# A hypergraph stage turned round: hyperedges on the partitions instead of features

## The chip, the cores and the metric

One Trainium2 chip, all 8 cores. Each core computes one of the 8 batch entries on its own, with no traffic between the cores. The time is device microseconds of the slowest core. The cores are two dies of four (cores 0 to 3, cores 4 to 7).

## What is computed

x is 8 x 1024 nodes x 64 features. Four graph layers follow each other, each as x = layernorm(x + layer(x)): an adaptive graph convolution, a two-step diffusion, an attention with 8 heads and an output head, and the hypergraph attention. Only the last is changed. With N = 1024 nodes, E = 64 hyperedges, F = 64 features, cut to what matters:

```
h     = x @ W                                        # node rows, n x f
alpha = softmax over nodes of leaky(h @ a_node) under the mask H.T     # e x n
agg   = alpha @ h                                    # e x f
beta  = sigmoid(h @ a_gn per node + agg @ a_ge per edge)               # e x n
he    = elu(beta[e,n] * h[n,f] + (1 - beta[e,n]) * agg[e,f])           # e x n x f
c     = softmax over e of score(elu(agg)) under the mask H             # n x e
g     = sum over e of c[n,e] * he[e,n,f]             # n x f
industry = (adj / deg) @ (x @ W_ind)
out   = mix of industry and g by a softmax of tanh(. @ fcW + fcb) @ av
```

The cube e x n x f has 4,194,304 elements a core, and each goes through a gate, an exponential and a weighting. Both kernels rewrite the argument of elu as w + agg with w = (h - agg) * beta. With r = relu(-w - agg) it is elu(y) = y - 1 + (r + exp(-r)), so the sum g falls into a sum over c * (r + exp(-r)) plus terms that small matmuls give ("closed" and "hsum").

## The kernel before, in words

Everything is written by hand as one instruction stream an engine, ordered by semaphores. `hypergraph_attention` (L849 to L1284) is one block.

**Layout of the cube.** Features lie on the partitions, twice (128 = 2 edges x 64 features), and nodes along the free axis (1024). A step handles two hyperedges, so there are EP = 32 steps, each over tiles of 128x1024. For step e:
- TensorE spreads two rows of beta over the partitions, `spread` (L982): a matmul of the constant `pick` with `beta_s`, two halves of 512 columns into a PSUM tile, and likewise two rows of the coefficients c from `c_s`. The two PSUM tiles `wide0` and `wide1` are shared by both kinds in turn (`fetches`, L897).
- VectorE makes w = (hT - agg) * beta rows, `gated` (L1198), three steps ahead (LEAD = 3). hT is in SBUF, agg is a scalar a partition.
- ScalarE makes r = relu(-w - agg) and exp(-r) (L1100, L1102), in three buffers each.
- GpSimd adds them, u = r + exp(-r) (L1148), in two buffers. The last step's add is VectorE's (L1256).
- VectorE multiplies u with the c rows, p (L1264), in two buffers.
- TensorE adds p over the two edges with `fold` into `pair`, `add_up` (L995), accumulating over all steps.

The rows are spread in float32r, a rounded format. So that nothing is lost, beta and c are held as a rounded upper part on partitions 0 to 63 and a rest on 64 to 127 (`beta_s`, `c_s`; L1187 to L1196, L1109, L1228), and `pick` adds the two.

**Ahead of the loop** stand: mask and fill of the node softmax on VectorE (L1154, L1158); x transposed; h; the alpha softmax (L1161 to L1168); agg; beta_tanh on ScalarE (L1088), beta; the edge scores, the softmax c (L1211 to L1224), transposing c to edge-major in `spare` (L1043), its split. GpSimd casts `pick` (L1135).

**Beside the loop**, `other_work` on TensorE (L1004) and VectorE (L1231) does the industry branch and the closed terms at fixed steps: IND, CLOSED, HSUM, IND_TANH, IND_ROWS, IND_SCORES = 1, 3, 4, 7, 10, 14. The eight chunks of the neighbour messages (`message_chunks`, L920) fill TensorE between the parts of the start. After the loop, g is mixed with the industry branch (L1059 to L1071, L1269 to L1284), then the last layer norm runs and the output is stored.

## Time and profile before

| | us |
|---|---|
| median of 3 runs (507.2 to 508.36) | 508.22 |
| the profiled execution, its time | 510.25 |
| its span on the slowest core (core 4) | 508.2 |
| the hypergraph block, first to last instruction | about 375 to 500 |
| last layer norm and store | 500 to the end |

The spans of the cores are 503.6 to 508.2 us, at granted TensorE clocks of 0.967 to 0.983. Over the span, TensorE is busy 89%, VectorE 75%, ScalarE 56%, GpSimd 18%. These are averages over four layers; the rows below are of the last one. Times in them count from the span's start, "idle before" is how long the engine stood still ahead of an instruction, and the name behind the arrow is what ended the wait. DVE is VectorE, ACT ScalarE, POOL GpSimd, PE TensorE's matmuls. L and a number is the line of the kernel before.

### The profile page before, as it was taken

Reading aid. Unit: us, or ns where it says so; the run is one execution under the profiler, and the core shown is the slowest. Engines: PE = TensorE matmul, PEld = TensorE weight load, DVE = VectorE, ACT = ScalarE, POOL = GpSimd, SP = SyncE. Lnnn points to the kernel's source line nnn. Section 1 sums busy time; section 2 is a strip of 40 time slices with the busy share of each in tenths; the row PEclk is TensorE's granted clock in tenths of the full one; section 3 lists DMA queues with packets and bytes.
Section 4 is the critical chain, followed back from the end, with each engine's and each line's share of the span. In section 5 each row is a group of like instructions: output and inputs, shape, how many; then the busy total and the mean of one; then the engine's idle time right before and its main releaser. Section 6 shows DMA issues by size and latency. Waiting matters only on the chain. (4 is left out here: it accounts for less than half of the span.)

```text
span 508.2 us, 6978 instructions; the slowest of 8 cores (503.6 to 508.2 us)
## 1 busy us (share of the span) xinstructions
PE 449.8 (89%) x2668; PEld 230.9 (45%) x2668; DVE 382.8 (75%) x518; ACT 282.7 (56%) x433; POOL 90.3 (18%) x52
## 2 busy tenths in 40 slices
PE   4899899779999999999999998976878789999981
PEld 1444655345545555555555454734643432343321
DVE  0008876699998888898989887179465798979975
ACT  1000111368767777777777767427433595978932
POOL 1000000000000010100000010100031287879940
PEclk9999999999999999999999999999979899989996
DMA  7978400400000000000000000000022000000000
GB/s 227 255 123 253 149 6 1 166 0 2 0 2 1 0 1 1 1 2 1 0 1 1 1 2 0 3 0 0 3 63 103 1 0 0 2 0 2 0 0 21
DMA packets 13616, 17.72 MB, mean 35 GB/s; under 512 B 8960, under 2 KB 10240, under 8 KB 13456
## 3 DMA queue, kind: packets, MB, share of 16 engines
q1 hardware_dynamic: 13584, 17.28, 12.5%
q8 instruction: 21, 0.34, 0.3%
q14 instruction: 11, 0.09, 0.1%
HBM read 17.02 MB, written 0.26 MB: 34 GB/s over the span
## 5 line engine op out<-in xcount | busy, mean ns | idle before, releaser
L647 ACT ACTIVATE l_probs<-l_probs,l_neg_max 128x1024 f32<-128x1024 f32 x72 | 82.9, 1151 | 33.4 <-DVE l_neg_max L735 33.4
L723 DVE TENSOR_TENSOR l_scaled_scores<-wide,adj_rows 128x1024 f32<-128x1024 f32 x72 | 87.8, 1219 | 11.0 <-PE wide L472 10.2
L658 ACT ACTIVATE l_probs_t<-pair 128x512 f32<-128x512 f32 x144 | 77.8, 593 | 25.9 <-PE pair L484 25.7
L484 PE MATMUL pair<-ident,l_probs 128*128 128x128 f32 x576 | 78.0, 279 | 13.1 <-ACT l_probs_t L658 8.7
L735 DVE CUSTOM_DVE_ANT_0 l_probs<-l_scaled_scores,l_probs 128x1024 f32<-128x1024 f32 x72 | 87.5, 1215 | 0.1
L484 PEld LDWEIGHTS pair<-ident,l_probs 128*128 128x128 f32 x576 | 61.7, 140 | 53.2 <-ACT l_probs L647 35.0
L472 PE MATMUL wide<-l_keys,l_xt 64*128 64x512 f32 x256 | 72.0, 641 | 0.2 <-DVE l_scaled_scores L723 0.2
L497 PE MATMUL spare<-l_probs_t,xn 128*64 128x256 f32 x480 | 65.1, 392 | 0.0
L730 DVE TENSOR_SCALAR l_probs<-l_scaled_scores 128x1024 f32<-128x1024 f32 x72 | 52.9, 735 | 8.0 <-PE pair L484 7.6
L497 PEld LDWEIGHTS spare<-l_probs_t,xn 128*64 128x64 f32 x480 | 29.1, 136 | 44.1 <-issue 30.1
L1203 DVE SCALAR_TENSOR_TENSOR adj_rows<-l_hT,l_agg_e,wide 128x1024 f32<-128x1024 f32 x32 | 40.8, 1278 | 3.9 <-PE wide L992 3.1
L1100 ACT ACTIVATE adj_rows<-adj_rows,l_nagg_e 128x1024 f32<-128x1024 f32 x32 | 36.7, 1146 | 9.7 <-DVE adj_rows L1203 8.9
L826 POOL TENSOR_TENSOR l_h2t<-l_h2t,l_mix_part 128x512 f32<-128x512 f32 x6 | 7.7, 1276 | 161.2 <-ACT l_mix_part L682 161.2
L364 ACT ACT_TABLE_LOAD x4 | 5.1, 1283 | 47.0 <-PEq L90 35.1
L1148 POOL TENSOR_TENSOR adj_rows<-adj_rows,l_leaky 128x1024 f32<-128x1024 f32 x11 | 26.7, 2428 | 10.6 <-ACT l_leaky L1102 8.0
L992 PE MATMUL wide<-l_beta_s,l_pick 128*128 128x512 f32 x64 | 23.5, 453 | 3.5 <-DVE adj_rows L1203 2.7
L992 PE MATMUL wide<-l_c_s,l_pick 128*128 128x512 f32 x64 | 23.4, 446 | 3.6 <-DVE adj_rows L1203 1.3
L472 PEld LDWEIGHTS wide<-l_keys,l_xt 64*128 64x128 f32 x256 | 19.3, 185 | 15.6 <-issue 13.2
L1148 POOL TENSOR_TENSOR adj_rows<-adj_rows,l_masked 128x1024 f32<-128x1024 f32 x10 | 23.9, 2389 | 7.4 <-ACT l_masked L1102 5.9
L1148 POOL TENSOR_TENSOR adj_rows<-adj_rows,l_alphaT 128x1024 f32<-128x1024 f32 x10 | 23.9, 2391 | 4.3 <-DVE l_beta_tanh L1264 1.4
L992 PEld LDWEIGHTS wide<-l_beta_s,l_pick 128*128 128x128 f32 x64 | 9.9, 192 | 28.2 <-DVE adj_rows L1203 22.1
L1264 DVE TENSOR_TENSOR l_weighted<-adj_rows,wide 128x1024 f32<-128x1024 f32 x16 | 19.4, 1215 | 1.4 <-issue 0.9
(281 smaller groups left out, 572.9 us busy)
## 6 DMA issues: line engine op xcount, KB each, us to landing
adjT<-in_adjT SPq DMA_DIRECT2D x8, 512.0 KB, 9.8
adj_rows<-in_adj SPq DMA_DIRECT2D x8, 512.0 KB, 9.8
adjT_early<-in_adjT SPq DMA_DIRECT2D x1, 2048.0 KB, 10.1
l_adjT_late<-in_adjT SPq DMA_DIRECT2D x1, 2048.0 KB, 10.3
l_w_raw<-in_weight SPq DMA_DIRECT2D x2, 768.0 KB, 18.4
l_whT<-in_WhT SPq DMA_DIRECT2D x2, 256.0 KB, 19.8
l_wh<-in_Wh SPq DMA_DIRECT2D x2, 256.0 KB, 5.4
l_maskT<-in_HT SPq DMA_DIRECT2D x2, 256.0 KB, 4.4
```

What stands on the lines that cost most here:

```text
L472: last = nc.tensor.matmul(half_of(k.wide[q % 2], h), a.xt[tile_of(h), c % 2, (c // 2) * P:(c // 2 + 1) * P], keys(i)[tile_of(h), :], start ...
L484: last = nc.tensor.transpose(k.pair[:, mc * P:(mc + 1) * P], a.probs[q % 3][:, mc * P:(mc + 1) * P], k.ident[:, :])
L497: last = nc.tensor.matmul(ctx_bank(n)[tile_of(t), g * 2 * P:(g + 1) * 2 * P], values(block), a.probs_t[g][:, block, t * 2 * P:(t + 1) * 2 ...
L647: nc.scalar.activation(a.probs[q % 3][:, :], a.probs[q % 3][:, :], ACT.Exp, bias=a.neg_max[:, col:col + 1], scale=-1.0, accum_out=a.sums[: ...
L658: nc.scalar.activation(a.probs_t[n % 2][:, h * G:(h + 1) * G, turned_columns(c)], turned_block[:, h * G:(h + 1) * G, :], ACT.Copy).then_in ...
L723: nc.vector.tensor_tensor(by_parity(a.scaled_scores[q % 2][:, :]), by_parity(k.wide[q % 2][:, :]), adj_by_parity(q % NC), ALU.mult).then_i ...
L730: nc.vector.tensor_scalar(a.probs[q % 3][:, :], a.scaled_scores[q % 2][:, :], 0.0, MASKED, ALU.is_equal, ALU.mult).then_inc(filled, 1)
L735: nc.vector.tensor_tensor_reduce(out=a.probs[q % 3][:, :], in0=a.scaled_scores[q % 2][:, :], in1=a.probs[q % 3][:, :], scale=-1.0, scalar= ...
L992: last = nc.tensor.matmul(half(rows_of[kind, e], h), both, half(src, h), start=True, stop=True)
L1100: nc.scalar.activation(r_t[e % 3], w_t[e % 3], ACT.Relu, bias=nagg_e[:, e:e + 1], scale=-1.0).then_inc(r_done, 1)
L1148: nc.gpsimd.tensor_tensor(u_t[e % 2], r_t[e % 3], e_t[e % 3], ALU.add).then_inc(u_done, 1)
L1203: nc.vector.scalar_tensor_tensor(out=w_t[e % 3], in0=hT[:, :], scalar=agg_e[:, e:e + 1], in1=rows_of["beta", e][:, :], op0=ALU.subtract, o ...
```

## The change

Hyperedges now lie on the partitions, twice (128 = 2 features x 64 edges), and a step handles two features, so there are FP = 32 steps over tiles of the same 128x1024. What was a row (beta, c) now has the shape of the tile and stays: beta in SBUF, c in PSUM (`spare`, now also called `c_of_nodes`). What was resident (h) is now spread: two rows of h a step, in alternating `wide` tiles. agg for two features is a scalar a partition (`agg_f`).

- h is held as rounded upper part and rest in `h_s` (ScalarE copy ahead of that of hT, VectorE subtraction `h_split` before the reciprocal; the alpha transposes wait for it). The splits of beta and c are gone, as are GpSimd's two halves of beta. VectorE makes both halves of `beta`.
- `mask` and `fill` are made by GpSimd behind the pick casts; three small memsets make `ones_at` ahead of them. The adding matmul's stationary operand is a window of `ones_at` that puts the two sums into rows i and i + 32 of the output, instead of `fold`.
- `gated(0)` stands ahead of the score product, `gated(1)` ahead of the node sum, `gated(2)` behind `coef`. Message chunks 3 to 6 stand behind spreads 1 and 2.
- u has three buffers instead of two. The last exponential is written to `wide1` in PSUM, and VectorE's last add reads it there.
- As `spare` holds c for good, all small results of the industry branch share one PSUM bank (`shared_bank`, the right half of `pair`), so ind_tanh is made in two halves, and the steps of `other_work` are 1, 3, 4, (7, 10), 13, 17. It stands ahead of add_up in the step.

```diff
@@ TensorE
+                rows_of = lambda i: k.wide[(i + 1) % 2]
...
+                def spread(i):
+                    if i == 0:
+                        pe.wait_ge(pick_ready, 1)
+                        pe.wait_ge(half_age_ready, 1)
+                    elif i == 1:
+                        pe.wait_ge(tanh_e_ready, 1)
+                        pe.wait_ge(pick_ready, PICKS)
+                    else:
+                        pe.wait_ge(w_done, i - 1)
+                    both = pick[:, i, :, :].rearrange("p j e -> p (j e)")
+                    for h in range(2):
+                        last = nc.tensor.matmul(half(rows_of(i), h), both, half(h_s, h), start=True, stop=True)
+                    last.then_inc(h_rows, 1)
+                def add_up(i):
+                    pe.wait_ge(p_done, i + 1)
+                    if i == 0:
+                        pe.wait_ge(messages_read, 1)
+                        pe.wait_ge(ones_ready, 3)
+                    for t in range(2):
+                        last = nc.tensor.matmul(pair[tile_of(t), 0:H2], ones_at[:, FP - 1 - i:FP - 1 - i + F], half(p_t[i % 2], t), start=i == 0, stop=i == LAST)
+                    last.then_inc(summed, 1)
...
+                    elif i == IND_SCORES:
+                        pe.wait_ge(ind_rows_ready, 1)
+                        for c in range(NC):
+                            last = nc.tensor.matmul(shared_bank[:, c:c + 1], ind_tanh[:, place(c):place(c) + P], w.cols[:, 1:2], start=True, stop=True)
...
                 spread(1)
+                message_chunks(range(3, 4))
+                spread(2)
+                message_chunks(range(4, 7))
                 pe.wait_ge(coef_ready, 1)
+                pe.wait_ge(beta_tanh_ready, 2)
...
                 message_chunks(range(7, 8)).then_inc(messages_in_psum, 1)
-                for e in range(EP):
-                    spread(fetches.index(("c", e)))
-                    if e >= 1:
-                        add_up(e - 1)
-                    if e + LEAD + 1 < EP:
-                        spread(fetches.index(("beta", e + LEAD + 1)))
-                    other_work(e)
-                add_up(EP - 1)
+                for i in range(FP):
+                    if i + LEAD < FP:
+                        spread(i + LEAD)
+                    other_work(i)
+                    if i >= 1:
+                        add_up(i - 1)
+                add_up(LAST)
@@ ScalarE
                 act.wait_ge(h_in_psum, 1)
+                nc.scalar.activation(h_s[:, :], k.wide[0][:, :], ACT.Copy).then_inc(h_hi, 1)
                 nc.scalar.activation(hT[:, :], k.wide[0][:, :], ACT.Copy).then_inc(hT_ready, 1)
...
+                    nc.scalar.activation(k.wide[1][:, :] if i == LAST else e_t[i % 3], r_t[i % 3], ACT.Exp, scale=-1.0).then_inc(e_done, 1)
+                act.wait_ge(agg_cols, 2)
+                exponential(0)
                 act.wait_ge(coef_step, 4)
                 nc.scalar.activation(lg[:, :, :], lg[:, :, :], ACT.Exp).then_inc(coef_exp, 1)
...
                 exponential(1)
+                act.wait_ge(c_in_psum, 1)
+                nc.scalar.activation(c_and_cbeta[0:F, :], c_of_nodes[0:F, :], ACT.Copy).then_inc(c_copied, 1)
+                exponential(2)
@@ GpSimd
+                nc.gpsimd.memset(ones_at[:, :], 0.0).then_inc(ones_ready, 1)
+                for j in range(2):
+                    pool.wait_ge(ones_ready, 1 + j)
+                    nc.gpsimd.memset(ones_at[tile_of(j), (j + 1) * FP - 1:(j + 1) * FP], 1.0).then_inc(ones_ready, 1)
...
+                nc.gpsimd.tensor_scalar(mask[:, :, :], w.h_rows[:, :, :], 0.0, None, ALU.is_gt).then_inc(mask_step, 1)
+                pool.wait_ge(mask_step, 1)
+                nc.gpsimd.tensor_scalar(fill[:, :, :], mask[:, :, :], -1.0, -NEG, ALU.add, ALU.mult).then_inc(mask_step, 1)
+                for i in range(LAST):
+                    pool.wait_ge(e_done, i + 1)
+                    if i >= 3:
+                        pool.wait_ge(p_done, i - 2)
+                    nc.gpsimd.tensor_tensor(u_t[i % 3], r_t[i % 3], e_t[i % 3], ALU.add).then_inc(u_done, 1)
@@ VectorE
+                dve.wait_ge(h_hi, 1)
+                dve.wait_ge(hT_ready, 1)
+                nc.vector.tensor_tensor(h_s[E:P, :], k.wide[0][E:P, :], f32(h_s[E:P, :]), ALU.subtract).then_inc(h_split, 1)
...
+                def gated(i):
+                    dve.wait_ge(h_rows, i + 1)
+                    if i >= 3:
+                        dve.wait_ge(r_done, i - 2)
+                    nc.vector.scalar_tensor_tensor(out=w_t[i % 3], in0=rows_of(i)[:, :], scalar=agg_f[:, i:i + 1], in1=beta[:, :],
                                                    op0=ALU.subtract, op1=ALU.mult).then_inc(w_done, 1)
...
+                dve.wait_ge(c_in_psum, 1)
+                dve.wait_ge(c_copied, 1)
+                for i in range(FP):
+                    if i + LEAD < FP:
+                        gated(i + LEAD)
+                    if i == FP - 2:
+                        dve.wait_ge(e_done, FP)
+                        dve.wait_ge(p_done, FP - 3)
+                        nc.vector.tensor_tensor(u_t[LAST % 3], r_t[LAST % 3], k.wide[1][:, :], ALU.add).then_inc(last_u_done, 1)
+                    if i == FP - 1:
                         dve.wait_ge(last_u_done, 1)
                     else:
+                        dve.wait_ge(u_done, i + 1)
+                    if i >= 2:
+                        dve.wait_ge(summed, i - 1)
+                    nc.vector.tensor_tensor(p_t[i % 2], u_t[i % 3], c_of_nodes[:, :], ALU.mult).then_inc(p_done, 1)
+                    other_work(i)
```

## Rows read from the trace of the kernel before

**Rows 1.** VectorE's groups, 404.9 to 492 us: count | busy, mean ns | idle before, releasers.

```profile
L1203 DVE SCALAR_TENSOR_TENSOR adj_rows<-l_hT,l_agg_e,wide 128x1024 f32<-128x1024 f32 x30 | 38.3, 1278 | 3.9 <-PE wide L992 3.1
L1264 DVE TENSOR_TENSOR l_weighted<-adj_rows,wide 128x1024 f32<-128x1024 f32 x16 | 19.4, 1215 | 1.4 <-issue 0.9 <-PE wide L992 0.4
L1264 DVE TENSOR_TENSOR l_beta_tanh<-adj_rows,wide 128x1024 f32<-128x1024 f32 x16 | 19.4, 1214 | 0.7 <-PE wide L992 0.5 <-issue 0.2
```

**Rows 2.** Timeline of two late steps: start, duration, engine, line, operands, idle before.

```profile
474.86 1.21 DVE L1264 TENSOR_TENSOR l_beta_tanh<-adj_rows,wide 128x1024 f32<-128x1024 f32 x1
...
476.02 1.28 DVE L1203 SCALAR_TENSOR_TENSOR adj_rows<-l_hT,l_agg_e,wide 128x1024 f32<-128x1024 f32 x1
...
476.21 2.40 POOL L1148 TENSOR_TENSOR adj_rows<-adj_rows,l_alphaT 128x1024 f32<-128x1024 f32 x1
...
477.22 1.22 DVE L1264 TENSOR_TENSOR l_weighted<-adj_rows,wide 128x1024 f32<-128x1024 f32 x1
...
477.80 0.73 PE L992 MATMUL wide<-l_beta_s,l_pick 128*128 128x512 f32 x2
...
478.57 1.28 DVE L1203 SCALAR_TENSOR_TENSOR adj_rows<-l_hT,l_agg_e,wide 128x1024 f32<-128x1024 f32 x1
478.58 2.40 POOL L1148 TENSOR_TENSOR adj_rows<-adj_rows,l_leaky 128x1024 f32<-128x1024 f32 x1
```

**Rows 3.** Timeline around the node scores.

```profile
448.37 1.84 PE L1031 MATMUL spare<-l_cols,l_ind_tanh 128*128 128x1 f32 x16
...
450.83 1.98 PE L1001 MATMUL pair<-l_beta_tanh,fold 128*64 128x512 f32 x4
...
452.74 1.22 PE L992 MATMUL wide<-l_beta_s,l_pick 128*128 128x512 f32 x2
...
454.00 1.28 DVE L1203 SCALAR_TENSOR_TENSOR adj_rows<-l_hT,l_agg_e,wide 128x1024 f32<-128x1024 f32 x1 [1.78 <-PE wide L992]
```

**Rows 4.** A stretch: length, busy PE, PEld, DVE, ACT, POOL; clock, DMA, GB/s.

```profile
447.00:457.00 10.00, 9.01 (x38) 4.65 (x36) 7.29 (x8) 6.64 (x7) 6.97 (x4) 0.83 0.00 0
```

**Rows 5.** Timeline of the stage's tail.

```profile
486.04 2.38 POOL L1148 TENSOR_TENSOR adj_rows<-adj_rows,l_leaky 128x1024 f32<-128x1024 f32 x1
...
487.25 2.25 DVE L1256 TENSOR_TENSOR adj_rows<-adj_rows,l_masked 128x1024 f32<-128x1024 f32 x1
...
492.94 0.69 DVE L1269 TENSOR_TENSOR l_messages<-l_hsum,pair 128x512 f32<-128x512 f32 x1 [1.18 <-PE pair L1001]
```

**Rows 6.** Timeline of the stage's start.

```profile
375.13 4.37 POOL L1135 CAST l_pick<-fold 128x1024 fp32r<-128x1024 f32 x4 [52.72 <-POOLq L349]
...
375.57 0.87 DVE L1154 TENSOR_SCALAR l_mask<-l_h_rows 128x512 f32<-128x512 f32 x1
...
376.36 0.41 DVE L1156 COPY l_xt<-wide 128x256 f32<-128x256 f32 x1
...
380.29 1.22 DVE L1163 SCALAR_TENSOR_TENSOR l_leaky<-l_masked 128x1024 f32<-128x1024 f32 x1
...
382.82 1.15 ACT L1080 ACTIVATE l_alpha<-l_masked,l_neg_max 128x1024 f32<-128x1024 f32 x1 [1.05 <-DVE l_neg_max L1165]
```

**Rows 7.** Timeline ahead of the coefficients.

```profile
392.35 1.29 DVE L1196 TENSOR_TENSOR l_beta_s<-l_beta,l_beta_s 64x512 fp32r<-64x512 f32 x2
```

**Rows 8.** Timeline from the coefficients to the first weighted product.

```profile
399.34 3.60 PE L1043 MATMUL spare<-ident,l_coef 128*64 128x128 f32 x32 [2.51 <-DVE l_coef L1224]
...
404.00 1.08 PE L929 MATMUL pair<-l_adjT_late,xn 128*64 128x512 f32 x4
...
407.34 1.21 DVE L1264 TENSOR_TENSOR l_beta_tanh<-adj_rows,wide 128x1024 f32<-128x1024 f32 x1
```

**Rows 9.** Timeline, a product of VectorE beside GpSimd's add.

```profile
414.49 0.69 DVE L1237 TENSOR_TENSOR l_ind<-spare,rdeg_halves 128x512 f32<-128x512 f32 x1
...
414.75 2.39 POOL L1148 TENSOR_TENSOR adj_rows<-adj_rows,l_masked 128x1024 f32<-128x1024 f32 x1
```

**Rows 10.** A stretch of the attention before this stage, columns as in rows 4.

```profile
336.20:339.60 3.40, 2.26 (x8) 0.60 (x8) 3.40 (x5) 0.41 (x1) 0.00 (x0) 1.00 0.00 0
```

More of the change, by code:

```diff
@@ L973, in _ @@
+                spread(0)
                 pe.wait_ge(he_ready, 1)
@@ L976, in _ @@
                 nc.tensor.matmul(pair[:, AGG], alpha_x[:, :], w.w_raw[:, 0, 0:F], start=True, stop=True).then_inc(agg_in_psum, 1)
+                pe.wait_ge(closed_ready, 2)
                 pe.wait_ge(tanh_e_ready, 1)
-                pe.wait_ge(closed_ready, 2)
                 nc.tensor.matmul(pair[:, SCORES], w.cols[:, 1:2].broadcast_to([P, P]), tanh_e[:, :], start=True, stop=True).then_inc(scores_in_psum, 1)
-                message_chunks(range(4, 5))
-                def spread(f):
-                    kind, e = fetches[f]
-                    if f >= 2:
-                        before, e2 = fetches[f - 2]
-                        pe.wait_ge(w_done if before == "beta" else p_done, e2 + 1)
-                    src = beta_s if kind == "beta" else c_s
-                    both = pick[:, e, :, :].rearrange("p j f -> p (j f)")
-                    for h in range(2):
-                        last = nc.tensor.matmul(half(rows_of[kind, e], h), both, half(src, h), start=True, stop=True)
-                    last.then_inc(beta_rows if kind == "beta" else c_rows, 1)
@@ L1044, in _ @@
-                last.then_inc(cT_in_psum, 1)
-                spread(2)
-                spread(3)
+                        last = nc.tensor.matmul(c_of_nodes[tile_of(t), place(c):place(c) + P], coef[:, c, :], k.ident[:, :], start=True, stop=True)
+                last.then_inc(c_in_psum, 1)
                 message_chunks(range(7, 8)).then_inc(messages_in_psum, 1)
-                pe.wait_ge(c_split, 2)
-                for e in range(EP):
-                    spread(fetches.index(("c", e)))
-                    if e >= 1:
-                        add_up(e - 1)
-                    if e + LEAD + 1 < EP:
-                        spread(fetches.index(("beta", e + LEAD + 1)))
-                    other_work(e)
```

249 lines of the change are left out of this document (96 added, 153 removed).

## The prediction, made before the result was known

> **What bounds the kernel now.** The chain that ended last lies in the final normalisation alone (its first piece starts at 500.09 us), so it says nothing of the loop. I read instead the groups of instructions, then the timeline, then the stretches.
>
> The groups [rows 1] show what VectorE does in the 32 steps: one gated product (L1203) of 1.28 us and one weighted product (L1264) of 1.21 us a step. Ahead of them it idles 3.9 + 1.4 + 0.7 = 6.0 us, and the first of these idles ends mostly with TensorE's spreading matmuls. VectorE is the bound, and it is held up by a little.
>
> The timeline of two late steps [rows 2] shows the beat. From product to gate is 476.02 - 474.86 = 1.16 us and from gate to product 477.22 - 476.02 = 1.20, so a step could take 2.36. The next gate starts only at 478.57, 1.35 after the product at 477.22, because the beta rows for it were still being spread (477.80 + 0.73 = 478.53). GpSimd's adds follow each other at 478.58 - 476.21 = 2.37 us. So two engines could run at 2.36 to 2.37 a step, and this one takes 478.57 - 476.02 = 2.55; every other step has that extra 0.15 to 0.19, so two take about 4.91 and one 2.46.
>
> The one large hole is at the node scores [rows 3]: 16 one-column matmuls (448.37, 1.84 us), then the adding matmuls take 1.98 us at the lower level of the clock and the spreading of two half rows 1.22 instead of 0.73; the gate at 454.00 has waited 1.78. In this stretch of 10 us VectorE is busy 7.29 and the granted clock is 0.83 [rows 4]: 2.7 of the 6.0 us of idle time are here.
>
> At the tail GpSimd's last add ends at 488.42, while VectorE's own add for the last step (L1256, both inputs in SBUF) starts at 487.25 and takes 2.25 us [rows 5]; a product of the same size takes 1.21. It stood 1.04 us behind GpSimd. Then 492.94 is where the sum g begins.
>
> **The change part by part.** Sums are made against the profiled execution: 510.25 us, span 508.2; the median of the three runs shown is 508.22, so I subtract the same gain from that.
>
> *The loop.* Both kernels have 32 steps, with one gated product, one rectifier, one exponential, one GpSimd add and one weighted product of 128x1024 each. Hence no vector work goes. What goes is one of two spreads a step: 2 matmuls of 0.73 us together, on an engine that spends 0.73 + 0.73 + about 1.08 (a four-record product [rows 8]) = 2.54 a step and will spend 1.81 of 2.36. Beta is resident in SBUF, the coefficients in PSUM, and GpSimd gets a third sum buffer. The spread for step i+3 now waits only for the gate two steps back, so the PE wait ahead of a gate should vanish outside the scores: after a product ends at T, adding takes until T+1.1, spreading until T+1.83, and the gate that needs it comes at T+2.36. Cover: 0.5 us.
>
> At the scores that cover is too small. The 1.84 us of small matmuls stand ahead of add_up and of the next spread, so both come late: at full clock by about 0.7 us, at the lower level, where adding costs 1.98 and spreading 1.22 as in rows 3, by about 2.1. I take 2.1, as the one-column matmuls stay what they are. I leave 0.5 us for what I can't place (the first steps, where ScalarE's queue is late). So of 6.0 us idle, 3.4 go.
>
> The last exponential is written to PSUM and VectorE's own add reads it from there. Between 1.21 (like a product with one PSUM input [rows 1]) and 2.25 (as now [rows 5]) I take 1.21: gain 1.0. Writing an exponential to PSUM instead of SBUF occurs once; at worst it costs a few tenths. Loop and tail together: 3.4 + 1.0 = -4.4, from 492.94 - 407.34 = 85.6 us to 81.2.
>
> *The start.* Mask and fill leave VectorE. The first (L1154, 0.87 us) holds the copy of x transposed until 376.36; ScalarE's half is done about when it would be without it, so 0.3 us are gained [rows 6]. They go to GpSimd, behind three small memsets (about 0.5 us with their waits) and the pick casts (4.37 for 4 of 128x1024, so 0.55 for 512 columns; by L1148 at 2.39 for 1024 columns 1.2 each). GpSimd is then busy until 381.2 to 382.5 instead of 379.5, and the two VectorE instructions with both inputs in SBUF, L1163 at 380.29 and its successor, fall into that. By the 1.04 us of rows 5 each could lose up to 1.0. I take +0.6 in all, between 0 and +1.8. The Trainium skill (SBUF — State Buffer, "SBUF: two separate sides") says that GpSimd and a VectorE instruction with two SBUF inputs take an exclusive lock, and the loser stands still for the whole of the other's instruction; by that, 487.25 + 2.25 is GpSimd's end at 488.42 and 1.08 more, and the trace agrees; it would put the loss here at 0.6 to 1.2 us.
>
> New here are a second ScalarE copy of h (rounded), ahead of the old one, and VectorE's subtraction for its lower half, 64x1024. ScalarE idles 1.05 us before its exponential at 382.82 [rows 6], which an added pass over 128x1024 (that exponential itself takes 1.15) just about fills; the subtraction takes the place where VectorE waits for that exponential. I take +0.1; if neither is hidden, 1.0 each, so 0 to +2. The first spread falls where message chunk 3 was, nothing.
>
> *Before the coefficients.* The two beta corrections (1.29 us) right ahead of the score product (L1211) [rows 7] go, and a gate (1.28) takes their place ahead of it. But the gate can begin sooner, as the half of beta that waited behind GpSimd now doesn't; -0.5, between 0 and -0.8. The gate moves with it, so the first exponential is early and no longer waits behind that of the coefficients.
>
> *From the coefficients to the first product* [rows 8]. The 32 transposing records take 3.60 us from 399.34, so end at 402.94; then come c rounded by ScalarE, VectorE's correction of the lower half, two gates and the first product at 407.34: 4.4 us. After the change: the last message chunk 1.08, spread 3 with 0.73, one gate 1.28, which makes 3.1 after the transposes; the ScalarE copy of c (about 1.0) is covered by the first two. Gain 1.3. It costs nothing more where VectorE waits for that copy, as the spread is later. If the transposes ran at full clock (TensorE idles less ahead of them), up to 1.4 more, which I don't count.
>
> Sum of the start: -0.3 + 0.6 + 0.1 - 0.5 - 1.3 = -1.4. All: -1.4 - 4.4 = -5.8, so 510.25 becomes 504.4, and 508.22 becomes 502.4.
>
> One operand changes place: the gate read hT from SBUF and the spread rows from PSUM, and now reads rows from PSUM first and beta from SBUF second. If that made it collide with GpSimd, a gate would cost up to 2.25. The product L1237 has just these places (PSUM first, SBUF second), started at 414.49 beside GpSimd adds, one of which starts at 414.75 and keeps its 2.39, and took 0.69 for 512 columns [rows 9]. I take 0.
>
> **Rivals.**
>
> *B, the beat is set by hand-overs, not by the spreading.* GpSimd at 2.37 has no reserve against VectorE at 2.36, and both could keep slipping to 2.46. For it: GpSimd starts at 476.21, right after the product ended. Against it: the third sum buffer frees just this. Then only 0.6 us of the idle time goes, with the tail's 1.0: 1.4 + 1.6 = 3.0 gained, 505.2.
>
> *C, slower: TensorE's clock.* It loses 0.73 us of work a step and pauses 0.55 in every step. If it were granted 1.2 GHz in the loop, a step costs 1.22 + 1.98 = 3.2 us [rows 3], 0.84 over 2.36, and TensorE becomes the bound. From 7 such steps of 32 on the gain of 5.8 is gone. With half of the steps it is 16 x 0.84 = 13.4 less 5.8: 7.6 slower, 515.8. For it: the clock did drop once in the loop, after the small matmuls. Against it: it stood at 1.00 over a stretch with only 8 matmul records and 2.26 us busy of 3.4 [rows 10]; the changed loop has 6 records in 2.36, so 8.6 in 3.4. And a slow TensorE is a busy one, which brings the clock back. The Trainium skill (TensorE: Matmul & The Clock Gate, "A second HAM failure mode: psum-queue depth-cycling") reports a kernel in which small pauses between groups of matmuls made the clock swing between its levels; that would be this rival, and rows 10 speak against it here.
>
> *D, no gain.* The start's savings are eaten by the GpSimd collisions (+1.8) and the rounded h (+2), and the loop is as in B: 0.3 + 0.5 + 1.3 + 1.6 - 3.8 = -0.1, so 508.3.
>
> *E, more:* no hole at the scores (2.1) and fast transposes (1.4): 498.9.
>
> **Chances.** Forecast 0.56, B 0.19, E 0.12, C 0.07, D 0.06. The forecast itself spans 500 to 504.5. The range goes from 498.8 (E) to 506.2 (B with half of D's losses). What this kernel's measurement can tell from no change is about 0.3%, 1.5 us. Faster: forecast, B and E, 0.87; same 0.05; slower 0.08.
>
> **What would show it.** Right: no VectorE idle ahead of gates outside the scores; start-to-start of gates 2.36 to 2.38; first product to g about 81 us; the first product 1.4 us earlier in the stage. The step of the collisions shows in L1163's successor lasting over 1.3 us. B shows as 2.46 between gates with VectorE released by GpSimd. C shows as a granted clock well under 1.00 and spreads of 1.2 us in the loop. What would make it wrong: a gate that lasts over 1.4 us, or products that wait for GpSimd.

## The result, and the profile after

The changed kernel takes 503.28 us (median of 10 runs, from 502.37 up), the one before 508.29 (10 runs beside them, 506.41 to 510.14). The ratio is 0.9896, with a 95% interval of 0.9879 to 0.9914: 5.3 us faster, 4.4 to 6.2. In some executions here the cores of one die run at a lower clock and take some per cent longer (522.74 is one), and every ratio leaves those out. 502.4 was predicted.

The profiled execution of the changed kernel took 502.6 us, its span is 500.5 us (core 5; the eight cores lie between 495.8 and 500.5). The pair of profiles, 510.25 and 502.6, shows 7.7 us, more than the runs do, because the profiled execution of before was 2 us above its own median and that of the changed kernel 0.7 below. The sizes are read from the stage lengths of all eight cores of each profile, taken from the start times of VectorE's instructions (medians over the cores, us):

| Stretch of the stage | before | after |
| --- | --- | --- |
| stage start to masked product | 3.84 | 2.42 |
| to half_age | 9.42 | 10.33 (core 3: 11.76) |
| to the score product | 4.92 | 4.47 |
| to the coefficients | 4.92 | 4.91 |
| to the first weighted product | 8.37 | 5.68 |
| to the sum g | 85.65 | 81.62 (cores 3, 6, 7: 78.3 to 78.6) |
| to the end (last layer norm) | 11.30 | 11.30 |

These lengths come from the same two executions and hold the same surplus: from the first row to the last it is 127.9 us before and 120.7 after, 7.2 apart, where the runs show 5.3. Part of the surplus lies in the loop. In the kernel before it took 84.1 us on cores 2 and 6, where the clock did not fall at the scores (1.00 from 447 to 457 us), and 85.6 to 87.7 on the others. In the last two kernels of this document, whose loop is the one of before, the medians are 84.8 and 84.4. So the loop's gain is 2.5 to 4.0 us, by how often the clock falls in the kernel before. On its five longer cores the loop of the changed kernel varies little, 81.6 to 81.9.

**VectorE in the loop.** Its groups from 402 to 484 us of the changed kernel, in the columns of [rows 1]:

```profile
L1202 DVE SCALAR_TENSOR_TENSOR adj_rows<-wide,l_agg_f,l_beta 128x1024 f32<-128x1024 f32 x29 | 37.1, 1280 | 3.8 <-PE wide L984 3.8
L1260 DVE TENSOR_TENSOR l_weighted<-adj_rows,spare 128x1024 f32<-128x1024 f32 x11 | 13.3, 1212 | 0.0
...
L1240 DVE TENSOR_TENSOR l_coef<-xn,l_ind_rows 128x512 f32<-128x512 f32 x1 | 4.8, 4758 | 0.0
```

The gate (L1202) has the same 1280 ns, with its operands the other way round, and the product (L1260) the same 1212. The idle time ahead of the gates is 3.8 us, in [rows 1] 3.9, but it lies elsewhere: 2.54 of it is ahead of gate 3, which stands before the first product (below). From the first product on only 0.37 and 0.84 are left. The idle time ahead of the products is gone. New is the third line: one add of 512 columns that took 4.8 us.

**A late step**, the timeline of the changed kernel, which answers to [rows 2]:

```profile
472.41 1.28 DVE L1202 SCALAR_TENSOR_TENSOR adj_rows<-wide,l_agg_f,l_beta 128x1024 f32<-128x1024 f32 x1
...
472.55 1.08 PE L994 MATMUL pair<-l_weighted,l_ones_at 128*64 128x512 f32 x4 [0.58 <-DVE l_weighted L1260]
...
473.56 0.73 PE L984 MATMUL wide<-l_h_s,l_pick 128*128 128x512 f32 x2
473.60 1.22 DVE L1260 TENSOR_TENSOR l_beta_tanh<-l_u,spare 128x1024 f32<-128x1024 f32 x1
...
473.80 2.41 POOL L1152 TENSOR_TENSOR adj_rows<-adj_rows,l_masked 128x1024 f32<-128x1024 f32 x1
474.73 1.28 DVE L1202 SCALAR_TENSOR_TENSOR adj_rows<-wide,l_agg_f,l_beta 128x1024 f32<-128x1024 f32 x1
```

Gate to gate is 474.73 - 472.41 = 2.32 us, and the spread ends at 474.29, 0.44 before the gate that reads it. VectorE is never released by another engine: it has become the bound alone.

**The hole.** Timeline of the changed kernel, core 5, where [rows 3] stood, and under it its two stretches and a later one in the columns of [rows 4]:

```profile
445.23 1.84 PE L1029 MATMUL pair<-l_cols,l_ind_tanh 128*128 128x1 f32 x16
445.37 2.36 POOL L1152 TENSOR_TENSOR adj_rows<-adj_rows,l_leaky 128x1024 f32<-128x1024 f32 x1
445.83 4.76 DVE L1240 TENSOR_TENSOR l_coef<-xn,l_ind_rows 128x512 f32<-128x512 f32 x1
...
447.69 2.34 POOL L1152 TENSOR_TENSOR adj_rows<-adj_rows,l_masked 128x1024 f32<-128x1024 f32 x1
...
450.51 1.27 DVE L1202 SCALAR_TENSOR_TENSOR adj_rows<-wide,l_agg_f,l_beta 128x1024 f32<-128x1024 f32 x1
...
452.96 1.92 PE L994 MATMUL pair<-l_weighted,l_ones_at 128*64 128x512 f32 x4 [4.22 <-DVE l_weighted L1260]
...
456.08 1.28 DVE L1202 SCALAR_TENSOR_TENSOR adj_rows<-wide,l_agg_f,l_beta 128x1024 f32<-128x1024 f32 x1 [0.84 <-PE wide L984]
```

```profile
444.00:450.00 6.00, 4.75 (x28) 2.73 (x24) 6.00 (x3) 2.95 (x3) 6.00 (x3) 1.00 0.00 0
450.00:457.00 7.00, 4.04 (x10) 1.04 (x10) 6.16 (x6) 4.41 (x4) 2.90 (x3) 0.76 0.00 0
460.00:470.00 10.00, 7.26 (x26) 1.98 (x24) 10.00 (x9) 9.55 (x9) 9.99 (x5) 1.00 0.00 1
```

L1240 is the sum x_and_ind, with both inputs in SBUF. It is issued at 445.83 and ends at 450.59. Of its 4.76 us it works about 0.55 (450.59 less the 450.03 at which GpSimd's second add ends); the rest it stands behind two adds of GpSimd that follow each other. VectorE counts as busy all that time (6.00 of 6.00), so no view of idle time shows this hole. It shows on the other engines: TensorE has no product to add from 448.74 on and waits 4.22 us of the stretch (its group at 452.96 takes 1.92 instead of 1.08), the granted clock is 0.76, and a gate then waits 0.84 for a spread. The third stretch is the steady loop: VectorE 10.00 of 10, GpSimd 9.99, clock 1.00.

On core 3 the same instruction stood behind one add only:

```profile
444.11 2.35 POOL L1152 TENSOR_TENSOR adj_rows<-adj_rows,l_leaky 128x1024 f32<-128x1024 f32 x1
444.62 2.40 DVE L1240 TENSOR_TENSOR l_coef<-xn,l_ind_rows 128x512 f32<-128x512 f32 x1
...
446.43 2.82 POOL L1152 TENSOR_TENSOR adj_rows<-adj_rows,l_masked 128x1024 f32<-128x1024 f32 x1
```

It took 2.40 us, and the add after it 2.82 instead of 2.4: here VectorE went ahead of the next add. Cores 3, 6 and 7 did it this way, the other five as core 5; that is the difference of 3.1 us between 78.5 and 81.6 in the table. The kernel before paid 1.28 us for it (timeline, core 4):

```profile
443.61 2.39 POOL L1148 TENSOR_TENSOR adj_rows<-adj_rows,l_alphaT 128x1024 f32<-128x1024 f32 x1
...
445.26 1.28 DVE L1244 TENSOR_TENSOR l_coef<-xn,l_ind_rows 128x512 f32<-128x512 f32 x1
...
445.96 2.82 POOL L1148 TENSOR_TENSOR adj_rows<-adj_rows,l_leaky 128x1024 f32<-128x1024 f32 x1
```

GpSimd's adds follow each other without a pause here too (443.61 + 2.39 = 446.00, and the next starts at 445.96). What differs is where VectorE comes in: 1.65 us into the running add, so only 0.74 of it was left, while on cores 3 and 5 above it comes in about 0.5 us after the add's start.

**The start.** Timeline of the changed kernel, core 5, which answers to [rows 6]:

```profile
376.35 3.99 POOL L1143 CAST l_pick<-fold 128x1024 fp32r<-128x1024 f32 x4
...
379.60 1.81 DVE L1164 SCALAR_TENSOR_TENSOR l_leaky<-l_masked 128x1024 f32<-128x1024 f32 x1
...
380.31 2.46 POOL L1144 TENSOR_SCALAR l_mask<-l_h_rows 128x512 f32<-128x512 f32 x1
...
381.44 1.51 DVE L1166 CUSTOM_DVE_ANT_0 l_masked<-l_leaky,l_fillT 128x1024 f32<-128x1024 f32 x1
...
383.00 1.23 DVE L1170 TENSOR_TENSOR l_h_s<-wide,l_h_s 64x1024 fp32r<-64x1024 f32 x1
```

The pick casts and the mask on GpSimd lie beside L1164 and L1166. L1164 took 1.81 and L1166 1.51 us, where L1163 took 1.22 in [rows 6], and the mask itself, 512 columns, took 2.46, where the fill of the same size behind it took 0.62.

**From the coefficients to the first product**, which answers to [rows 8]:

```profile
398.00 0.73 DVE L1225 TENSOR_TENSOR l_coef<-l_lg,l_node_rinv 128x512 f32<-128x512 f32 x1
...
398.79 1.97 PE L1048 MATMUL spare<-ident,l_coef 128*64 128x128 f32 x32 [0.50 <-DVE l_coef L1225]
...
401.54 1.19 PE L984 MATMUL wide<-l_h_s,l_pick 128*128 128x512 f32 x4
...
402.47 1.28 DVE L1202 SCALAR_TENSOR_TENSOR adj_rows<-wide,l_agg_f,l_beta 128x1024 f32<-128x1024 f32 x1 [2.54 <-PE wide L984]
...
403.67 1.21 DVE L1260 TENSOR_TENSOR l_beta_tanh<-adj_rows,spare 128x1024 f32<-128x1024 f32 x1
```

The transposes take 1.97 instead of 3.60 us, after TensorE has idled 0.50 instead of 2.51. On cores 0 to 2 it idled 2.04 and 2.05, and the transposes took 1.97 all the same. From their end (400.76) to the first product at 403.67 are 2.9 us, where 3.1 were predicted; gate 3 has waited 2.54 us for its spread, most of the loop's 3.8 us of idle time.

### The profile page after: what moved, and what is told of

Same layout as the page of the kernel before. It is cut to its first block and busy times, and to the rows that moved or that the text cites. A ratio compares the mean times of both kernels' runs of the same rounds, so it can differ in the third digit from the quotient of the medians.

```text
span 500.5 us, 6847 instructions; the slowest of 8 cores (495.8 to 500.5 us)
## 1 busy us (share of the span) xinstructions
PE 432.8 (86%) x2604; PEld 219.5 (44%) x2604; DVE 381.2 (76%) x513; ACT 282.7 (56%) x433; POOL 90.8 (18%) x55
## 5 line engine op out<-in xcount | busy, mean ns | idle before, releaser
L1102 ACT ACTIVATE adj_rows<-adj_rows,l_nagg_f 128x1024 f32<-128x1024 f32 x32 | 36.7, 1146 | 13.6 <-DVE adj_rows L1202 12.6
L1202 DVE SCALAR_TENSOR_TENSOR adj_rows<-wide,l_agg_f,l_beta 128x1024 f32<-128x1024 f32 x32 | 40.9, 1279 | 3.9 <-PE wide L984 3.8
L826 POOL TENSOR_TENSOR l_h2t<-l_h2t,l_mix_part 128x512 f32<-128x512 f32 x6 | 7.7, 1278 | 161.2 <-ACT l_mix_part L682 161.2
L994 PE MATMUL pair<-l_weighted,l_ones_at 128*64 128x512 f32 x64 | 18.1, 645 | 10.3 <-DVE l_weighted L1260 10.2
L994 PE MATMUL pair<-l_beta_tanh,l_ones_at 128*64 128x512 f32 x64 | 18.4, 654 | 7.9 <-DVE l_beta_tanh L1260 7.8
L1152 POOL TENSOR_TENSOR l_u<-adj_rows,l_alphaT 128x1024 f32<-128x1024 f32 x10 | 23.9, 2387 | 6.7 <-ACT l_alphaT L1104 6.6
L984 PE MATMUL wide<-l_h_s,l_pick 128*128 128x512 f32 x64 | 24.7, 472 | 0.0
L984 PEld LDWEIGHTS wide<-l_h_s,l_pick 128*128 128x128 f32 x64 | 10.4, 203 | 26.2 <-issue 22.0
```

The source lines that it names most:

```text
L994: last = nc.tensor.matmul(pair[tile_of(t), 0:H2], ones_at[:, FP - 1 - i:FP - 1 - i + F], half(p_t[i % 2], t), start=i == 0, stop=i == LAST)
L1102: nc.scalar.activation(r_t[i % 3], w_t[i % 3], ACT.Relu, bias=nagg_f[:, i:i + 1], scale=-1.0).then_inc(r_done, 1)
L1152: nc.gpsimd.tensor_tensor(u_t[i % 3], r_t[i % 3], e_t[i % 3], ALU.add).then_inc(u_done, 1)
L1202: nc.vector.scalar_tensor_tensor(out=w_t[i % 3], in0=rows_of(i)[:, :], scalar=agg_f[:, i:i + 1], in1=beta[:, :], op0=ALU.subtract, op1=ALU ...
```

## The experiments

### The sum out of the loop

```diff
-                    elif i == IND_ROWS + 3:
-                        dve.wait_ge(ind_rows_ready, 1)
-                        nc.vector.tensor_tensor(x_and_ind[:, :, :], x, ind_rows[:, :, :], ALU.add).then_inc(mix_step, 1)
...
+                dve.wait_ge(ind_rows_ready, 1)
+                nc.vector.tensor_tensor(x_and_ind[:, :, :], x, ind_rows[:, :, :], ALU.add).then_inc(mix_step, 1)
                 dve.wait_ge(summed, FP)
```

> The product x_and_ind (128x512, both inputs in SBUF) is moved from step 16 of the loop to behind the last weighted product; nothing else. Theory port: in the changed kernel it stands behind two GpSimd adds in a row on 5 of 8 cores (4.76 us) and behind one on 3 (2.40), because at a beat of 2.32 GpSimd leaves no gap. Then the loop from first product to g falls from 81.6 us on five cores and 78.4 on three to 77.0 to 77.5 on all eight, and the time by about 4. Rival scores: the hole belongs to the 16 one-column matmuls and the low clock that comes with them; then VectorE stands still about 2 us there in any case, the loop stays at or above 79.5, and the time falls by at most 1.5.

Measured: ratio to before 0.979 (0.9745 to 0.9835, from two executions), the profiled execution 496.26 us. First product to g takes 76.2 to 76.7 us on all eight cores, a little under the 77.0 to 77.5 expected. The timeline at the scores (core 3):

```profile
443.89 1.84 PE L1029 MATMUL pair<-l_cols,l_ind_tanh 128*128 128x1 f32 x16
...
445.68 1.22 DVE L1257 TENSOR_TENSOR l_weighted<-l_u,spare 128x1024 f32<-128x1024 f32 x1
...
447.44 1.28 DVE L1202 SCALAR_TENSOR_TENSOR adj_rows<-wide,l_agg_f,l_beta 128x1024 f32<-128x1024 f32 x1 [0.54 <-PE wide L984]
```

The gate ahead of this one starts at 444.49, so this step takes 2.95 us, and the next one 2.33. The scores' group of 1.84 us costs 0.54 of waiting (0.54 or 0.55 on all eight cores, at a granted clock of 1.00), not the 2.1 of my sum. With L1240 out of the loop, the loop is 5 us shorter on the five cores where L1240 stood behind two adds and 2 us on the other three; that is the stalled instruction and what followed from it.

### The same sum with its second operand in PSUM

```diff
+                        pe.wait_ge(mix_step, 1)
...
-     nc.vector.tensor_tensor(x_and_ind[:, :, :], x, ind_rows[:, :, :], ALU.add).then_inc(mix_step, 1)
+     nc.vector.tensor_tensor(x_and_ind[:, :, :], x, shared_bank.rearrange("p (c f) -> p c f", f=F), ALU.add).then_inc(mix_step, 1)
```

> The changed kernel with x_and_ind left in step 16, but its second operand read from PSUM, where the same numbers stand, instead of from the copy in SBUF; TensorE's node scores then wait for it. Theory port (two SBUF inputs shut out by GpSimd's back-to-back adds): L1240 takes 0.7 us instead of 2.4 or 4.8, the loop 76.5 to 77.5 us on all cores. Rival place (that point of the loop loses time whatever the operands): 4.7 us on some cores as before.

Measured: 504.23 us in one profiled execution. First product to g 78.6 to 80.2 us, a miss against 76.5 to 77.5. Its timeline (core 0):

```profile
448.47 0.68 DVE L1241 TENSOR_TENSOR l_coef<-xn,pair 128x512 f32<-128x512 f32 x1
...
449.30 2.19 PE L1030 MATMUL pair<-l_cols,l_ind_tanh 128*128 128x1 f32 x16 [1.26 <-DVE l_coef L1241]
...
454.59 1.28 DVE L1203 SCALAR_TENSOR_TENSOR adj_rows<-wide,l_agg_f,l_beta 128x1024 f32<-128x1024 f32 x1 [3.11 <-PE wide L984]
```

The sum, in its old place, takes 0.68 us beside GpSimd's adds, where both inputs in SBUF took 2.40 or 4.76. So it is the second SBUF operand, not the place or the length. The gain is lost elsewhere: since the scores may overwrite the bank only after the sum, TensorE waits 1.26 us, its small group takes 2.19 and a later gate waits 3.11 (1.80 to 3.46 on the eight cores). The granted clock is 0.63 from 450 to 453 us here. That is the hole which I had predicted for the change, at the lower clock; it comes where the scores start late. As this kernel changes the operand and the wait together, only the duration of the sum can be read from it, not what the operand alone would do to the loop.

### The start without GpSimd

The mask and the fill go back to VectorE, into its waits for the message matmuls, and the second half of the pick casts goes behind the shifted alpha.

```diff
+                for n in range(PICKS):
+                    if n == 2:
+                        pool.wait_ge(alpha_shifted, 1)
...
-                nc.gpsimd.tensor_scalar(mask[:, :, :], w.h_rows[:, :, :], 0.0, None, ALU.is_gt).then_inc(mask_step, 1)
-                nc.gpsimd.tensor_scalar(fill[:, :, :], mask[:, :, :], -1.0, -NEG, ALU.add, ALU.mult).then_inc(mask_step, 1)
...
+                nc.vector.tensor_scalar(mask[:, :, :], w.h_rows[:, :, :], 0.0, None, ALU.is_gt).then_inc(mask_step, 1)
                 dve.wait_ge(alpha_x_in_psum, 1)
...
+                dve.wait_ge(mask_step, 1)
+                nc.vector.tensor_scalar(fill[:, :, :], mask[:, :, :], -1.0, -NEG, ALU.add, ALU.mult).then_inc(mask_step, 1)
```

> GpSimd is taken off the alpha softmax: mask and fill on VectorE behind the alphaT copy and the alpha_x product (where it waits for TensorE), two of the four pick casts behind the reduction, the memsets last. Theory port: L1164 and L1166 return from 1.81 and 1.51 us to 1.22 each, so from the first masked product to half_age 10.3 us falls to 9.4 and the time by 0.9. Rival rounding: the 0.9 us are the second copy of h and the subtraction; then 10.3 stays and the time doesn't move.

Measured: ratio 0.9882 (0.9836 to 0.9928), which alone can't be told from the change's own 0.9896. The stage lengths can: masked product to half_age takes 9.41 us on four cores and 9.56 and 9.83 on two, instead of 10.33. The timeline of core 2:

```profile
376.51 1.22 DVE L1163 SCALAR_TENSOR_TENSOR l_leaky<-l_masked 128x1024 f32<-128x1024 f32 x1
```

L1163 and its successor are back at 1.22 or 1.23 us on all eight cores. As the second copy of h and the subtraction are still there and 9.41 is the length before, these two cost nothing in this stretch; the 0.9 us were the collisions. On cores 3 and 5 the stretch took 11.05, as TensorE's clock fell: L960 takes 1.77 and 1.98 us there, behind a wait of 1.28 and 1.27. The changed kernel has the same on its core 3 (timeline):

```profile
381.76 1.06 PE L953 MATMUL wide<-ident,l_alpha 128*128 128x128 f32 x8 [2.25 <-ACT l_alpha L1082]
...
383.69 1.98 PE L960 MATMUL wide<-l_alphaT,xn 128*64 128x128 f32 x16 [0.65 <-DVE l_alphaT L1174]
```

TensorE waits 2.25 us for ScalarE's exponential, and a group behind it (L960) takes 1.98 us, where the other seven cores have the full clock (1.09 where the group is seen whole). So the stretch has two lengths, and the clock makes the longer one. Cores 0 to 2 of the changed kernel waited 2.25 us as well and kept the clock, so the wait alone does not decide it.

### The two together, and with an early gate 3

Two more kernels combine edits. One has the sum out of the loop and the quiet start. The other has these two and a third edit, which spreads feature pair 3 ahead of the transposes and makes gate 3 there:

```diff
+                spread(3)
                 pe.wait_ge(coef_ready, 1)
...
-                    if i + LEAD < FP:
+                    if 0 < i < FP - LEAD:
                         spread(i + LEAD)
...
+                gated(3)
                 dve.wait_ge(c_in_psum, 1)
```

The early gate alone:

> Spread 3 stands ahead of the coefficients' transposes instead of behind the last message chunk, and gate 3 ahead of VectorE's wait for them. Theory queue: VectorE's 2.5 us of idle time ahead of gate 3 are the queue on TensorE; with the gate moved, from coefficients to first product 5.7 us becomes 3.9 to 4.1 (2.8 to the end of the transposes, 1.0 for ScalarE's copy) and the time falls by 1.6. Rival: the saving comes back in the first steps, as GpSimd's sum 2 ends no earlier: then the first product is early and the stage isn't.

Measured: ratio 0.9879 (0.9855 to 0.9902). Coefficients to first product falls from 5.68 to between 3.9 and 4.0 us (5.45 on three cores), and first product to g takes 81.4 to 84.2. What is won ahead of the loop comes back in it. (On seven cores x_and_ind took 4.7 to 4.8 us here, so part of the 84.2 is that; the next two kernels, which have it out of the loop, compare better.)

> All three edits together (late x_and_ind, quiet start, early gate). If they are independent the gains add: 4 + 0.9 + 1.6 = 6.5 us under the changed kernel, about 497. If they overlap (a later part waits for something else once the first is gone), under 5.

Measured, three edits: ratio 0.9743 (0.9719 to 0.9766), the profiled execution 494.27 us. That is 7.8 us under the changed kernel, somewhat more than the 6.5 expected. Stages: 9.41, 4.0 (5.45 on two cores), and 76.8 to 78.4 us for the loop.

> The late x_and_ind and the quiet start together, without the early gate. If the early gate's saving comes back in the first steps, this is within 0.5 us of the kernel with all three (ratio to before 0.974 to 0.976); if it is worth its 1.6 us, 0.977 to 0.979.

Measured, two edits: ratio 0.9757 (0.9736 to 0.9777), median 495.79 us. Stages: 9.41 and 5.67 (medians), and 76.2 to 76.6 for the loop. The difference to the three edits, 0.0014 or 0.7 us, lies within either interval. The early gate wins 1.67 us ahead of the loop and loses 0.6 to 1.8 in it. Both beat the changed kernel by 7 to 8 us (0.9896 against 0.9757 and 0.9743); they are the best versions here.

### Rival B: sum buffers

Two buffers in the changed kernel, where it has three, and three in the kernel before, where it has two:

```diff
-        w_t, r_t, u_t = adj_tiles[0:3], adj_tiles[3:6], adj_tiles[6:8] + [sb("u2", [P, N])[:, :]]
+        w_t, r_t, u_t = adj_tiles[0:3], adj_tiles[3:6], adj_tiles[6:8]
```

> The changed kernel with two sum buffers u instead of three. Theory spread (the second spread a step set the beat): gates stay at 2.32 us. Rival B (the hand-over between GpSimd and VectorE set it): the beat returns to about 2.46, the loop gets 3 us longer.

Measured: 502.75 us in one profiled execution, and the beat (start of one late gate to start of the next) stays 2.33. First product to g lies between 77.0 and 81.0 us: on three cores x_and_ind took 0.98 us, on five 3.30 to 3.33. So the third buffer of the change buys no shorter beat; it only moves the point at which VectorE meets GpSimd's add.

> The kernel before with three sum buffers u instead of two, nothing else. Theory spread: the beat stays at 2.46 and the loop at 84.1 to 85.7 us. Rival B: the beat falls to about 2.36 and the loop by 2 to 3 us.

Measured: 507.75 us in one profiled execution, and the beat stays 2.46. First product to g takes 83.0 to 86.6 us (median 84.3), where 84.1 to 85.7 was expected; that is no shorter than the loop of the last kernel of this document, 84.4, which has two buffers. So the number of buffers sets the beat in neither kernel. What sets 2.46 is seen in TensorE's timeline of this one (core 0):

```profile
464.58 0.74 PE L992 MATMUL wide<-l_c_s,l_pick 128*128 128x512 f32 x2
...
465.25 1.08 PE L1001 MATMUL pair<-l_weighted,fold 128*64 128x512 f32 x4
...
466.26 0.73 PE L992 MATMUL wide<-l_beta_s,l_pick 128*128 128x512 f32 x2
...
467.03 0.74 PE L992 MATMUL wide<-l_c_s,l_pick 128*128 128x512 f32 x2
```

The groups start 0.67, 1.01 and 0.77 us apart, 2.45 together: one step is two spreads and one adding group, and TensorE runs them back to back. In the profile of the kernel before it is busy 9.75 of the 10 us from 460 to 470, in the changed kernel 7.26. The kernel before was bound by TensorE.

### Spreading twice and three times

The changed kernel with the same spread repeated from pair 4 on:

```diff
-                    for h in range(2):
+                    for h in (0, 1, 0, 1) if i >= 4 else (0, 1):
```

> The changed kernel with each spread of rows of h from step 4 on issued twice, same result, so TensorE has its old load a step (0.73 + 0.73 + 1.08). Theory spread: the beat of the gates returns to 2.45 to 2.6 us with TensorE as what VectorE waits for. Rival B: stays at 2.32 to 2.36.

Measured: 500.07 us in one profiled execution, a beat of 2.36, not 2.45 to 2.6. By the words of this test that speaks for rival B. But TensorE did not get its old load back (it is busy 9.22 of the 10 us from 460 to 470, and 9.75 in the kernel before), as the added matmuls stand in the same group and cost less than a spread of their own. The next kernel adds more. First product to g is 79.9 us on all cores: that is below the changed kernel's 81.62, since x_and_ind took 1.88 to 1.91 us on all eight and stood behind one add only.

> The changed kernel with each spread from step 4 on issued three times, same result. Twice gave a beat of 2.36 us, as TensorE's chain from a product's end (adding about 1.05, then 4 spreading matmuls 1.19) is 2.3. Theory chain: the beat is the longer of VectorE's 2.32 and this chain, so with 6 matmuls (1.65) 2.75 to 2.9. Rival: TensorE's load is not what sets the beat, then under 2.5.

Measured: 507.15 us in one profiled execution, a beat of 2.596, where 2.75 to 2.9 was expected and under 2.5 by the rival. The timeline of core 0:

```profile
477.39 1.08 PE L994 MATMUL pair<-l_beta_tanh,l_ones_at 128*64 128x512 f32 x4
...
478.40 1.66 PE L984 MATMUL wide<-l_h_s,l_pick 128*128 128x512 f32 x6
...
479.99 1.08 PE L994 MATMUL pair<-l_weighted,l_ones_at 128*64 128x512 f32 x4
...
480.10 1.28 DVE L1202 SCALAR_TENSOR_TENSOR adj_rows<-wide,l_agg_f,l_beta 128x1024 f32<-128x1024 f32 x1 [0.19 <-PE wide L984]
```

Six matmuls in one group take 1.66 us, two 0.73: each further pair costs (1.66 - 0.73) / 2 = 0.46, not 0.73. (A group's end is modelled; the start of the next, 1.59 later, gives 0.43.) With three spreads TensorE is back to back (1.01 + 1.59 = 2.60) and the gate waits for it. The removed spread was a group of its own, at 0.67 to 0.77 from its start to the next group's, which may hold some waiting. So TensorE's load does set the beat once its groups together take longer than VectorE's 2.32 us.

### The clock at the transposes

Matmuls without a use, ahead of the wait for the coefficients in the kernel before, so that TensorE does not idle there:

```diff
                 message_chunks(range(5, 7))
+                keep_busy(nc, k, 20, spare)
                 pe.wait_ge(coef_ready, 1)
```

> The kernel before with 20 matmuls of 128x128 on constants ahead of the coefficients' transposes, while TensorE waits for them. Theory clock: the transposes run at full clock on all cores, 2.0 us instead of up to 3.6, and from coefficients to first product takes 7.1 us on all cores instead of 7.1 to 8.75. Rival: the spread of 7.1 to 8.75 has another cause; it stays.

Measured: 508.6 us in one profiled execution. The timeline of core 0, from the first of these matmuls to the transposes:

```profile
394.97 4.73 PE L45 MATMUL spare<-ident 128*128 128x128 f32 x40
...
399.63 1.97 PE L1044 MATMUL spare<-ident,l_coef 128*64 128x128 f32 x32
```

Their 40 records took 4.73 us, longer than the wait, so the transposes came late: coefficients to first product 9.19 to 10.8 us. The transposes took 1.97. A second try with 9:

> The kernel before with 9 instead of 20 matmuls of 128x128 on constants ahead of the coefficients' transposes; 20 ran 4.7 us, past the coefficients, and delayed the transposes by 0.6 to 2 us. Theory clock: TensorE isn't idle, the transposes take 2.0 us on all cores and from coefficients to first product it is 7.1 on all. Rival: 7.1 to 8.75 as before.

Measured: 509.98 us in one profiled execution. The transposes in the timeline of core 0:

```profile
396.15 1.97 PE L1044 MATMUL spare<-ident,l_coef 128*64 128x128 f32 x32 [0.32 <-DVE l_coef L1225]
```

The stretch is 7.11 to 7.13 us on all eight cores, where before has 7.11 to 8.75 (median 8.37). So idling cost the transposes up to 1.6 us, and 1.25 of what the change gained there is the clock. It is no fixed price: core 1 of the kernel before waited 2.51 us as well, and its transposes took 1.97. No gain in the whole time is shown.

## Why the prediction came out

502.4 was predicted, 503.28 measured, inside the range. The mechanism, one spread fewer a step, is the one that the runs show. That the total fell so near is in part luck: two terms of the loop missed in opposite directions, and the stretch ahead of the first product gained more than its term.

**The beat: right.** 2.36 was predicted, 2.32 measured. TensorE's second spread was the term: 2.54 a step by my sum, 2.45 in its timeline. The prediction called VectorE the bound, held up by a little; its own 2.54 for TensorE, above the 2.46 of the beat, already said that TensorE was. B (hand-overs) would have shown 2.46; both kernels with the other number of buffers keep their beat, and a third spread makes it 2.60 with TensorE back to back. Over 30 gates the 0.04 us are another 1.2 us that the sum did not have.

**The tail: right.** Priced at 1.21 instead of 2.25; on core 5 (timeline):

```profile
480.61 1.22 DVE L1253 TENSOR_TENSOR adj_rows<-adj_rows,wide 128x1024 f32<-128x1024 f32 x1
```

Writing the exponential to PSUM cost nothing: 1.03 us, and 1.06 for those written to SBUF.

**The hole at the scores: wrong.** I took 2.1 us of waiting from [rows 3], where the small group met a TensorE that had no reserve and a low clock. With one spread fewer and the clock at 1.00 it is 0.54. The prediction had about 0.7 for the full clock and took the 2.1 of the lower one. The step that failed is this one: I carried over the price of a hole at the lower clock. The same profile had shown the other price. On cores 2 and 6 of the kernel before the clock stayed at 1.00, the adding matmuls behind the scores took 1.08 instead of 1.98, and the gate waited 0.40 instead of 1.78 (gate to gate 3.70 instead of 5.20):

```profile
449.68 1.28 DVE L1203 SCALAR_TENSOR_TENSOR adj_rows<-l_hT,l_agg_e,wide 128x1024 f32<-128x1024 f32 x1 [0.40 <-PE wide L992]
```

That is core 2 of the kernel before, beside the last line of [rows 3]. So the clock made most of that hole, more than TensorE's full load did. A full-clock hole alone would have made the loop some 1.6 us better than forecast.

**A cost not in the sum: x_and_ind.** I took 1.28 as unchanged for it, as for all vector work. Its two SBUF operands made it stand behind one or two of GpSimd's adds: 1.1 to 3.5 us more for itself, and the rest behind it, where the clock was low. With it moved away, first product to g takes 76.6 us, against 81.6. I had priced exactly this wait at the tail [rows 5] and at the start, and did not go through the loop for other instructions with two SBUF inputs. GpSimd's adds follow each other without a pause around it in both kernels. What the change moved is the point at which VectorE meets the running add:

| Kernel | after the add's start, us | x_and_ind takes, us |
| --- | --- | --- |
| before | 1.63 to 1.66 | 1.28 to 1.31 |
| changed | 0.46 to 0.53 | 2.40 to 2.42 on three cores, 4.75 to 4.79 on five |
| changed, two sum buffers | 1.94 to 1.99 | 0.98 or 0.99 on three, 3.30 to 3.33 on five |
| changed, spread twice | 1.04 to 1.06 | 1.88 to 1.91 |
| changed, spread three times | 1.28 or 1.29 | 1.65 or 1.66 |

Each duration is what is left of the running add and about 0.55 us, and on some cores one whole add more. So 1.28 was the price of one meeting point, not of the instruction. Loop and tail were -4.4 predicted and -4.0 measured in the profiles (-2.7 and -3.1 against the loops of the last two kernels), as these errors nearly cancel.

The Trainium skill (SBUF — State Buffer, "SBUF: two separate sides") has GpSimd and a VectorE instruction with two SBUF inputs share an exclusive lock, where the loser stands for the whole of the other's instruction. The trace agrees, with 2.40 and 0.68 us for the same sum; it shows besides that the loser can lose again, to the next add (4.76).

**The start: right in size, one part missed.** Transposed x: -0.3 predicted, about -0.5 in the copies (2.90 to 2.37). The median of -1.4 for this stretch holds the clock's state as well. Collisions and the rounded h: +0.7 predicted, +0.9 measured, all of it collisions; L1166, the successor of L1164, lasted 1.51, over the 1.3 that was to show it. Missed was the second length of this stretch, where TensorE falls to the lower clock: 1.4 us more on core 3. The first product was to come 1.4 us earlier in the stage; it came 3.0 us earlier (30.8 and 27.8, medians), more than the sum through the clock at this place and at the transposes.

**Before the coefficients: right.** -0.5 predicted, -0.45 measured.

**Coefficients to the first product: half the size.** -1.3 predicted, -2.7 measured. Of the other 1.4, 1.25 are the transposes at full clock, which I had named (rival E) and not counted. They took 1.97 us on all cores of the changed kernel. The reason that I had given for it, less idling ahead of them, holds for five cores only; the other three idled 2.04 or 2.05 us and kept the clock.

**The rivals.** C (the clock in the loop) fell: the granted clock is 1.00 from 460 to 470 us on all eight cores, where TensorE is busy 7.1 to 7.7 of 10. Where x_and_ind held TensorE up it fell (0.76 above), and with that moved away it is 1.00 from 440 to 460 us on all eight cores. In the first and the last steps it falls on some cores (0.66 from 474 to 478 us on core 3), which the prediction did not have either. D did not happen: the rounded h cost no 2 us. E was half right, as its transposes came and its scores' hole was gone, but x_and_ind ate them. Turning the gate's operands round cost nothing (1280 and 1278 ns).

**What stays open.** Why three cores let VectorE in after one add and five after two. L1240 starts 0.46 to 0.50 us after an add on the five and 0.49 to 0.53 on the three. The ranges overlap, and with the quiet start a core lost twice at 0.53, so the meeting point alone does not decide it. The sum never lost twice where it came in 1.04 to 1.66 us after an add's start, on any of the 24 cores of the three kernels above. Why the clock falls on one core and not on another behind the same wait. The single executions of the buffer and spread kernels give beats well, but differences in total time of under 2 us poorly.

## What to carry to other kernels

Before changing an engine's beat, list every VectorE instruction in the loop that has two SBUF inputs, and ask whether a GpSimd operation will run beside it. Its price in the old trace is what was left of GpSimd's instruction when it came in, and any change of the beat moves that point: take 0.6 us to two of GpSimd's instructions as its range here, or give it an operand in PSUM, or move it to where GpSimd is idle. Such an instruction shows as busy time, so compare the duration of each group with others of its size, not only the idle time. The price of a wait holds only for the clock and the bound of the place it came from: work it out again for the changed kernel, and look first at the other cores of the same profile, where the same wait can have another length.

## What the runs showed of the hardware

- One add of 512 columns on VectorE beside back-to-back adds of GpSimd: 0.68 us with one operand in PSUM, 0.98 to 4.79 with both in SBUF, by where in an add it comes in and whether it loses to the next one too. It ends 0.53 to 0.56 us after the add it stood behind. GpSimd pays too: its add 2.82 instead of 2.4, the mask of 512 columns 2.46 where the fill took 0.62.
- Where TensorE's clock fell, it had waited 1.27, 1.89, 2.25, 2.51 or 4.22 us, and a group behind the wait took up to 1.8 times its duration (1.98 for 1.09, 3.60 for 1.97, 1.92 for 1.08). Other cores kept the clock behind waits of 1.27, 1.90, 2.25 and 2.51. In the steady part of the loop (460 to 470 us), where it pauses about 0.6 us in each step, it stayed at 1.00 on all eight cores.
- Two matmuls of 512 columns took 0.67 to 0.77 us as a group of their own, start to start, and 0.43 to 0.46 when they were appended to a group of the same kind.
